# Graph layer with residual norm: the second batch's x turned by VectorE instead of TensorE, and the opening stage reordered

**Profile.** How to read it: one execution, slowest core, us unless ns; L and a number is a source line. 1 busy time by engine, 2 the same in 40 slices (tenths; PEclk the granted TensorE clock), 3 DMA queues, 4 the chain that set the end, 5 groups by cost and what they waited for, 6 DMA issues and landing times.

```text
span 339.4 us, 6857 instructions
## 1 busy us (share of the span) xinstructions
PE 329.1 (97%) x2344; PEld 307.8 (91%) x2344; DVE 263.5 (78%) x690; ACT 256.7 (76%) x604; POOL 247.3 (73%) x280
## 2 busy tenths in 40 slices
PE   7999999999999999999999999999999999999992
PEld 4779998999989999998999999899999989999992
DVE  4798898797878878687787868788787868777675
ACT  3586848789696987969698796969779695979741
POOL 3256987969687795978779597877959774777822
PEclk9999999999999999999999999999999999999997
DMA  8997729527656572866557376655526463222204
GB/s 204 257 194 154 166 83 186 147 83 171 165 125 162 147 179 74 165 176 126 158 147 168 90 164 176 127 156 148 133 64 155 126 124 95 95 64 62 64 1 124
DMA packets 85050, 45.83 MB, mean 135 GB/s; under 512 B 33299, under 2 KB 83223, under 8 KB 85016
## 3 DMA queue, kind: packets, MB, share of 16 engines
q1 hardware_dynamic: 82998, 44.09, 54.7%
q10 hardware_dynamic: 1954, 1.31, 1.5%
q0 software_dynamic: 64, 0.00, 0.0%
HBM read 36.97 MB, written 8.42 MB: 134 GB/s over the span
## 4 chain that ended last, share of the span: by engine, by line
PE 91%; DVE 4%; DMA 1%; ACT 1%; issue 1%; SPq 0%; POOLq 0%; DVEq 0%; ACTq 0%; POOL 0%
PE feat_ps L383 12%; PE feat_ps L385 12%; PE feat_ps L384 12%; PE hop_ps L465 9%; PE hop_ps L467 9%; PE hop_ps L466 9%; PE hop_ps L485 8%; PE hop_ps L482 8%; PE hop_ps L481 8%; DMA x_res<-in_x_dram 1%; DVE expo L770 1%; DVE h L800 1%; PE feat_ps L406 0%; DVE y L810 0%; DVE stats L817 0%
## 5 line engine op out<-in xcount | busy, mean ns | idle before, releaser
L981 POOL TENSOR_TENSOR alpha_low<-expo,alpha_high 128x512 fp32r<-128x512 f32 x64 | 85.8, 1362 | 8.6 <-DVE alpha_high L775 8.6
L383 PE MATMUL feat_ps<-w_high,xt_high 128*128 128x512 f32 (+1 forms) x246 | 83.9, 341 | 1.3 <-DVE g_low L762 0.8
L384 PE MATMUL feat_ps<-w_low,xt_high 128*128 128x512 f32 (+1 forms) x246 | 83.6, 340 | 0.0
L385 PE MATMUL feat_ps<-w_high,xt_low 128*128 128x512 f32 (+1 forms) x246 | 83.5, 340 | 0.0
L968 POOL TENSOR_TENSOR g_low<-g,g_high 128x256 fp32r<-128x256 f32 x60 | 51.8, 863 | 30.6 <-ACT g_high L615 30.2
L465 PE MATMUL hop_ps<-g_high,alpha_high 128*128 128x258 f32 x256 | 72.8, 284 | 0.0
L467 PE MATMUL hop_ps<-g_high,alpha_low 128*128 128x258 f32 x256 | 72.3, 282 | 0.0
L466 PE MATMUL hop_ps<-g_low,alpha_high 128*128 128x256 f32 x256 | 71.8, 280 | 0.0
L485 PE MATMUL hop_ps<-g_low,alpha_high 128*128 128x256 f32 x240 | 67.1, 279 | 0.0
L482 PE MATMUL hop_ps<-g_high,alpha_low 128*128 128x256 f32 x240 | 67.1, 279 | 0.0
L481 PE MATMUL hop_ps<-g_high,alpha_high 128*128 128x256 f32 x240 | 67.0, 279 | 0.0
(11 more groups left out here) (105 smaller groups left out, 697.6 us busy)
## 6 DMA issues: line engine op xcount, KB each, us to landing
a_blk<-in_adj_dram SPq DMA_DIRECT2D x62, 256.0 KB, 4.5
x_res<-in_x_dram SPq DMA_DIRECT2D x60, 128.0 KB, 2.5
out_dram<-y SPq DMA_DIRECT2D x60, 128.0 KB, 2.4
x_blk<-in_x_dram SPq DMA_DIRECT2D x56, 128.0 KB, 3.7
si_row<-si_nodes SPq DMA_DIRECT2D x13, 256.0 KB, 3.7
w_raw<-in_L_gnn_Wk_dram SPq DMA_DIRECT2D x3, 256.0 KB, 5.0
x_res<-in_x_dram ACTq DMA_DIRECT2D x4, 128.0 KB, 5.1
a_blk<-in_adj_dram ACTq DMA_DIRECT2D x2, 256.0 KB, 7.0
```

What stands on the lines that cost most here:

```text
L383: pe.matmul(ps, xh, w_high[:, dt, c0:c1], start=(dt == 0), stop=False)
L384: pe.matmul(ps, xh, w_low[:, dt, c0:c1], start=False, stop=False)
L385: mm = pe.matmul(ps, xl, w_high[:, dt, c0:c1], start=False, stop=(dt == DT - 1))
L981: pool.tensor_tensor(alpha_low[:, n.slot, j, :], expo[:, j, :], alpha_high[:, n.slot, j, :].bitcast(F32), ALU.subtract).then_inc(alpha_spl ...
```

**Starting point.**

| | before |
|---|---|
| time, median of 3 | 342.22 us (341.5 to 342.47) |
| profiled execution, its own time | 341.2 us |
| its span in the profile | 339.4 us |
| TensorE (PE) busy | 329.1 us, 97% |
| VectorE (DVE) busy | 263.5 us, 78% |
| ScalarE (ACT) busy | 256.7 us, 76% |
| GpSimd (POOL) busy | 247.3 us, 73% |

**Task.**

```python
Xw = X @ Wv + bv
sj = Xw @ aw[:d, 0]
si = Xw @ aw[d:, 0]
e = leaky_relu(sj[:, None, :] + si[:, :, None] + ab[0], negative_slope=0.2)
alpha_matrix = A * exp(e)
transition = alpha_matrix / (sum(alpha_matrix, axis=-1, keepdims=True) + 1e-12)
H = 0; Xk = X
for k in range(3):
    H = H + Xk @ Wk[k] + bk[k]
    Xk = einsum('bij,bjd->bid', transition, Xk)
out = layernorm(x + relu(H))          # per batch, all in float32
```

**Modification.** The x of the second batch is loaded in blocks (half of it by ScalarE's queue, earlier than the residual copy was) and turned by VectorE; ScalarE makes its high part from the turned copy and GpSimd its low part, in place of TensorE's turn and VectorE's subtraction. The residual copy of that batch is loaded later. The bias is summed right after the turn of the first x, and no longer between the two halves of the first features. The folded columns are split before the rest of w0, and VectorE makes the high part of the first half of w0. The low parts of the first batch's last two alphas go from GpSimd to VectorE. The order of VectorE's work from the first alpha to the first hop's exit changes, and in the second iteration two tiles of xw0 are kept ahead of the turn of the fifth x. The warm-up products go from 4, 2, 2 to 4, 4, 1.

```diff
--- before.py
+++ after.py
@@ -12,7 +12,7 @@
 SLOPE = 0.2
 SUM_EPS = 1e-12
 VAR_EPS = 1e-5
-WARM_UPS = (4, 2, 2)
+WARM_UPS = (4, 4, 1)
 
 
 Batch = namedtuple("Batch", "at pair slot")
@@ -172,7 +172,7 @@
         bias_dot_made = sem("bias_dot_made")
         bias_high_made = sem("bias_high_made")
         bias_split = sem("bias_split")
-        w0_high_made = sem("w0_high_made")
+        w0_high_made = [sem(f"w0_high_made{dt}") for dt in range(DT)]
         w0_split = sem("w0_split")
         folded_high_made = sem("folded_high_made")
         folded_split = sem("folded_split")
@@ -288,8 +288,8 @@
 
         @block.sync
         def _(sp):
-            def load_x(n):
-                for q in range(NQ):
+            def load_x(n, quarters=range(NQ)):
+                for q in quarters:
                     sp.dma_start(x_blk[q * Q:(q + 1) * Q, n.slot], x_d[n.at, q]).then_inc(x_loaded[n.slot], 16)
 
             def load_a(n, quarters=range(NQ)):
@@ -302,7 +302,7 @@
 
             def next_x(m):
 
-                sp.wait_ge(xt_turned, DT * (m.at - 1))
+                sp.wait_ge(xt_turned, DT * m.at)
                 if m.at + 2 < B:
                     load_x(batch(m.at + 2))
 
@@ -341,10 +341,11 @@
             for c, k in enumerate((2, 1)):
                 sp.dma_start(w_raw[:, :, c * D:(c + 1) * D], wk_d[k]).then_inc(wa_loaded, 16)
             load_a(FIRST, range(NQ // 2))
-            load_res(SECOND, range(NQ // 2))
+            load_x(SECOND, range(NQ // 2))
             load_x(THIRD)
             load_a(SECOND)
-            load_x(batch(3))
+            load_res(SECOND)
+            next_x(SECOND)
             sp.wait_ge(adj_turned, NT)
             load_a(THIRD)
             next_x(THIRD)
@@ -408,8 +409,6 @@
                         mm = pe.matmul(ps, xl, w_high[:, dt, WA:WA + WB], start=False, stop=(dt == DT - 1))
                         if dt == DT - 1:
                             mm.then_inc(featB_done, 1)
-                    if dt == 0:
-                        sum_bias()
 
             def first_features_a(dt):
 
@@ -434,7 +433,6 @@
             def turn_natural(n):
 
                 pe.wait_ge(res_loaded[n.slot], 16 * NQ)
-                after(pe, xt_split, DT * n.at)
                 for dt in range(DT):
                     for t in range(NT):
                         mm = pe.transpose(natural_bank(dt)[:, t * P:(t + 1) * P], x_res[:, n.slot, t, dt::DT],
@@ -548,6 +546,7 @@
             warm_up(WARM_UPS[1])
             pe.wait_ge(ident_made, 1)
             turn_natural(FIRST)
+            sum_bias()
             warm_up(WARM_UPS[2])
             pe.wait_ge(folded_split, 1)
             first_features_b()
@@ -556,8 +555,6 @@
             first_features_a(1).then_inc(featA_done, 1)
             for t in range(1, NT):
                 features_a(FIRST, t)
-                if t == 1:
-                    turn_natural(SECOND)
             pe.wait_ge(ones_made, 1)
             begin_hop1()
             for b in range(B):
@@ -568,11 +565,11 @@
         def _(act):
             def high_x(m, dt):
 
-                if m.at < 2:
-                    act.wait_ge(natural_turned, DT * m.at + dt + 1)
+                if m == FIRST:
+                    act.wait_ge(natural_turned, dt + 1)
                     source = natural_bank(dt)
                 else:
-                    act.wait_ge(xt_turned, DT * (m.at - 2) + dt + 1)
+                    act.wait_ge(xt_turned, DT * (m.at - 1) + dt + 1)
                     source = xt[:, dt, :]
                 if dt == 0:
                     after(act, featA_done, NT * (m.at - 2))
@@ -674,31 +671,30 @@
             act.copy(aw_row[:, :, :].rearrange("p m e -> p (m e)"), aw_ps).then_inc(aw_kept, 1)
             for q in range(NQ // 2, NQ):
                 act.dma_start(a_blk[q * Q:(q + 1) * Q, FIRST.slot], a_d[FIRST.at, q]).then_inc(a_loaded[FIRST.slot], 16)
-            high_x(FIRST, 0)
-            act.wait_ge(w0_loaded, 16)
-            for dt in range(DT):
-                act.copy(w_high[:, dt, WA:WA + D], w_raw[:, dt, WA:WA + D]).then_inc(w0_high_made, 1)
-            high_x(FIRST, 1)
-            act.wait_ge(dots_made, 2 * DT)
-            act.copy(w_high[:, :, WA + D:], w_raw[:, :, WA + D:]).then_inc(folded_high_made, 1)
+            for q in range(NQ // 2, NQ):
+                act.dma_start(x_blk[q * Q:(q + 1) * Q, SECOND.slot], x_d[SECOND.at, q]).then_inc(x_loaded[SECOND.slot], 16)
             act.wait_ge(bk_loaded, 16)
             act.wait_ge(ab_loaded, 16)
             act.wait_ge(bias_dot_made, 1)
             act.copy(bias_high[:, :], bias_rows[:, :]).then_inc(bias_high_made, 1)
-            for q in range(NQ // 2, NQ):
-                act.dma_start(x_res[q * Q:(q + 1) * Q, SECOND.slot], res_d[SECOND.at, q]).then_inc(res_loaded[SECOND.slot], 16)
+            act.wait_ge(dots_made, 2 * DT)
+            act.copy(w_high[:, :, WA + D:], w_raw[:, :, WA + D:]).then_inc(folded_high_made, 1)
+            high_x(FIRST, 0)
+            high_x(FIRST, 1)
+            act.wait_ge(w0_loaded, 16)
+            act.copy(w_high[:, 1, WA:WA + D], w_raw[:, 1, WA:WA + D]).then_inc(w0_high_made[1], 1)
+            act.wait_ge(bias_summed, 1)
+            act.copy(bias_row[:, :], bias_ps).then_inc(bias_sum_kept, 1)
             act.wait_ge(wa_loaded, 2 * 16)
             for dt in range(DT):
                 act.copy(w_high[:, dt, 0:WA], w_raw[:, dt, 0:WA]).then_inc(wa_high_made, 1)
-            act.wait_ge(bias_summed, 1)
-            act.copy(bias_row[:, :], bias_ps).then_inc(bias_sum_kept, 1)
             leaky(FIRST, 0)
             exponential(FIRST, 0)
+            high_g2(FIRST, 0)
             leaky(FIRST, 1)
-            exponential(FIRST, 1)
-            high_g2(FIRST, 0)
             high_x(SECOND, 0)
             high_x(SECOND, 1)
+            exponential(FIRST, 1)
             high_g2(FIRST, 1)
             leaky(FIRST, 2)
             exponential(FIRST, 2)
@@ -723,8 +719,8 @@
             def turn_x(m, dt):
 
                 if dt == 0:
-                    dve.wait_ge(x_loaded[m.slot], 16 * NQ * m.pair)
-                if m != THIRD:
+                    dve.wait_ge(x_loaded[m.slot], 16 * NQ * (m.pair + m.slot))
+                if m != SECOND:
                     dve.wait_ge(xt_split, DT * (m.at - 1) + dt + 1)
                 dve.transpose(xt[:, dt, :].rearrange("p (t q c) -> p q t c", q=NQ, c=Q),
                               x_blk[:, m.slot, :, dt::DT].rearrange("p (q t) c -> p q t c", t=NT)).then_inc(xt_turned, 1)
@@ -773,6 +769,14 @@
             def high_alpha(n, j):
                 alphas_made(dve, n, j)
                 dve.tensor_copy(alpha_high[:, n.slot, j, :], expo[:, j, :]).then_inc(alpha_high_made, 1)
+
+            def low_alpha(n, j):
+
+                dve.wait_ge(alpha_split, j)
+                dve.wait_ge(alpha_high_made, j + 1)
+                dve.tensor_tensor(alpha_low[:, n.slot, j, :], expo[:, j, :],
+                                  alpha_high[:, n.slot, j, :].bitcast(F32),
+                                  ALU.subtract).then_inc(alpha_split, 1)
 
             def leave_hop1(b, t):
 
@@ -840,10 +844,12 @@
                     return
                 make_alpha(n, 0)
                 if b == SECOND:
+                    keep_xw0(FOURTH, 0)
+                    keep_xw0(FOURTH, 1)
                     turn_x(FIFTH, 0)
                     turn_x(FIFTH, 1)
-                    for t in range(NT):
-                        keep_xw0(FOURTH, t)
+                    keep_xw0(FOURTH, 2)
+                    keep_xw0(FOURTH, 3)
                     turn_si(FOURTH)
                 make_alpha(n, 1)
                 if x and b != SECOND:
@@ -891,7 +897,7 @@
                                       ALU.subtract, ALU.mult).then_inc(last_normalised, 1)
 
             def low_w0(dt):
-                dve.wait_ge(w0_high_made, dt + 1)
+                dve.wait_ge(w0_high_made[dt], 1)
                 dve.tensor_tensor(w_low[:, dt, WA:WA + D], w_raw[:, dt, WA:WA + D],
                                   w_high[:, dt, WA:WA + D].bitcast(F32), ALU.subtract).then_inc(w0_split, 1)
 
@@ -916,11 +922,13 @@
                                              1.0, 0.0, ALU.mult, ALU.add,
                                              w_raw[:, dt, column:column + 1]).then_inc(dots_made, 1)
                     dve.wait_ge(dots_made, half * DT + dt + 1)
-            low_x(FIRST, 0)
-            low_w0(0)
             dve.wait_ge(folded_high_made, 1)
             dve.tensor_tensor(w_low[:, :, WA + D:], w_raw[:, :, WA + D:], w_high[:, :, WA + D:].bitcast(F32),
                               ALU.subtract).then_inc(folded_split, 1)
+            dve.wait_ge(w0_loaded, 16)
+            dve.tensor_copy(w_high[:, 0, WA:WA + D], w_raw[:, 0, WA:WA + D]).then_inc(w0_high_made[0], 1)
+            low_w0(0)
+            low_x(FIRST, 0)
             low_w0(1)
             low_x(FIRST, 1)
             dve.wait_ge(wa_high_made, 1)
@@ -931,25 +939,29 @@
```

(26 more changed lines are left out.)

**Forecast.** TensorE was taken as busy almost without a gap from 22 to about 330 us, with VectorE's chain limiting the early gain. 0.1 + 0.45, about 0.6 us, gave 341.6 us, range 340.3 to 343.0.

**After the run.** Run time stayed within half a per cent, up by 0.45%.

The changed kernel took 343.84 us (median of 22 executions, 340.49 to 344.61) against 341.84 us before (22 executions, 341.2 to 342.5): a ratio of 1.0045, 95% interval 1.0034 to 1.0056. It is slower by about 2 us or half a per cent. The forecast was 341.6 us, in a range of 340.3 to 343.0 us; it was reckoned from the median of three, 342.22 us, which is 0.4 us above the median of the 22.

What follows compares the result with a forecast made beforehand.

Steps and rivals of the forecast that it cites:

- an earlier first exit from the hop: First alpha to first hop's exit: 0.8 and 1.02 us saved, about 2.0 added; counted as 0.1 us gained.
- a wait before the third batch's features: TensorE's wait of 0.45 us for xw0 goes, because two xw0 tiles move ahead of two turns.
- TensorE's path in the opening: Before the first alpha: earlier splits, bias sum moved, second x's turns (1.11 us) gone; first alpha ready 0.8 us earlier.
- VectorE's chain: Before the first exit: limits TensorE's gain; two low alphas (about 0.69 us each) added, 1.02 us idle hides part.
- The named way to slower: GpSimd's two new subtractions stretch VectorE's work: first exit 2.3 us later, time 343.9 us; slower had 0.16.

Runs made afterwards that it cites:

- the new opening alone: Kernel before with warm-ups 4, 4, 1, bias summed behind the first x's turn, folded columns split first, VectorE making half of w0's high part: 341.82 us, ratio 0.9998.
- the x part alone: Changed kernel with the opening of the kernel before (warm-ups 4, 2, 2, old bias place and split order), second x still turned by VectorE: 342.09 us, ratio 1.0020.

**Why the prediction was wrong.**

**The main cause: TensorE's clock.** The changed kernel is slower by 2 us because ahead of its first hop's fourth tile, in the first 30 us or so, TensorE spends more time at its lower granted clock, 1.2 instead of 2.4 GHz. It does so in two ways. In 18 of 26 executions, by their mean clock, the level falls once more after its rise and before TensorE is done; in a trace it does so for 3.4 us, right behind two new waits, of 0.55 and 0.99 us, for the low part of the second x on GpSimd. And the clock can rise late in the opening, as it does in one of the two traces. Two executions of the changed kernel, of 340.49 and 344.35 us, differ by 1.5 us through the fall, about 1.8 us through the late rise, and 0.6 us because the first batch's x came later. From the start of that fourth tile to the end both take 311.0 us.

**The fall is shown by experiment.** With idle products that fill the two waits, and nothing else changed, no execution had the fall (every mean granted clock was at 0.995 or more, and the fall takes it to about 0.993 or less), and the kernel took 342.13 us instead of 343.9 us; its ratio to the kernel before went from 1.0045 and 1.0062 in two timings to 1.0011. That is 1.2 to 1.7 us of the 2 us. Traces agree: from the product behind the second wait to the hop's fourth tile it is 9.98 and 10.02 us in the two traces with the fall, and 8.50, 8.49 and 8.50 us in three without it, one of them with filled waits.

**The late rise is shown in traces only.** Of six executions of the changed kernel whose mean clock rules the fall out, five took 343.0 to 344.0 us and one 340.49 us, so a fall is not needed to lose the 2 us. In the execution of 340.49 us the clock had risen by 8.7 us; in one with filled waits, of 343.58 us, it rose at 15.5 us. No run held the rise early, so what a late rise costs in the median is not measured.

**Do both halves of the change have to meet?** That is likely, and not shown. With the new opening alone there is no wait for a low part, every mean clock rules the fall out, and the kernel took 341.82 us (ratio 0.9998). With the second x turned by VectorE and the old opening, the two waits were as long (0.53 and 0.99 us), the one trace showed no fall, and it took 342.09 us (ratio 1.0020); there eight of twelve mean clocks leave a fall open. The sum of the two is 1.0018, the whole change was at 1.0045 and 1.0062. But each part is known only to 0.2% either way, so the excess of 0.3 to 0.4% is not clear of noise.

**The step that failed** was to take the time of TensorE's products as given and to put the wait for GpSimd's new low parts at nothing. The prediction said that TensorE is busy almost without a gap, so that only waits count; it added 0.1 us for an earlier first exit from the hop and 0.45 us for a wait before the third batch's features, and got 0.6 us. What the runs showed in its place is a wait of 1.5 us on GpSimd, and products that take 0.42 instead of 0.28 us for 3.4 us behind it and, in one of the two traces, until 13.9 us in the opening (10.9 us in the trace of before). In the one execution in which the clock rose early and stayed up, the total came out: 340.49 us against 341.2 us of the profiled execution before, 0.7 us less. That was partly luck: the exit came 0.05 us later instead of 0.1 us earlier, and what lies behind it became 0.75 us shorter instead of 0.45 us.

**TensorE's path in the opening.** The prediction counted 0.8 us for an earlier first alpha. In the execution with the early rise it was 1.14 us (15.44 against 16.58 us), and with the opening alone and an early rise the hop's fourth tile came 1.3 us earlier. Of that about 0.6 us is the clock, by an estimate: six products that started 0.21 us apart in the trace of before and 0.12 us apart here. But that is not the usual case: eight of twelve executions of the opening alone were at 341.6 to 343.0 us and four at 339.5 to 340.5 us, and their median is no gain. A late rise, at 12.8 to 19.7 us, was traced in four executions of kernels with the new opening or the new warm-ups; until then a product of 258 columns took 0.42 us instead of 0.28 us.

**VectorE's chain.** The prediction had the first exit from the hop 0.1 us earlier; with the early rise the hop's fourth tile came 0.05 us later (29.46 against 29.41 us), with 0.86 us of wait for the exit. The chain was read rightly, and its two sides were both too small: in single traces the opening saved about 1.3 us and the x part alone lost 1.4 us.

**The wait for xw0 before the third batch's features** (0.45 us) went as forecast, in every trace that has the new order of xw0 and the turns. It had cost more than it said: in the trace of before the product behind it started 0.73 us after the one ahead of it, where the changed kernel has 0.12 us. From the hop's fourth tile to the end it is 311.0 us in all five traces in which VectorE turns the second x, and 311.7 to 311.8 us in the three others.

**The named way to slower** was GpSimd's work stretching VectorE's, which would have put the first exit 2.3 us later and the time at 343.9 us. That is the measured time, but by coincidence. One high part did take 1.38 instead of 0.43 us beside GpSimd, yet with the early rise the exit was only 0.05 us later, and the loss came from TensorE's clock.

**Still open** is what in the opening makes the rise late. The warm-up products 4, 4, 1 alone did it (342.57 us, a rise at 19.7 us in the slowest execution); with 4, 2, 2 and the rest of the change the rise was still at 12.8 us. One pattern stands in the traces and was not tested: in the five with the warm-ups 4, 4, 1, TensorE waited 0.23 and 0.30 us for the first batch's x where the clock was up by about 9 us, and 0.62, 0.66 and 0.92 us where it rose at 19.7, 15.5 and 13.9 us. One of these three (19.7 us) is without the change's earlier load of the second x, so that load is not needed for it. The Trainium skill (TensorE: Matmul & The Clock Gate, section "Part 1: The HAM clock gate") says that the rise of a cold clock varies from run to run of one kernel; the two traces of the changed kernel agree, with a rise by 8.7 us and one at 13.9 us. The kernel before spreads too, over 340.5 to 342.6 us in 75 executions of four timings, but less than the changed one with 340.5 to 344.6 us.

**What to carry to other kernels.**

A kernel that is bound by TensorE pays for a short wait twice when the clock falls behind it: look at the granted clock of the stretch after every new wait, and at the length of equal products in the opening, before adding up idle times. When executions of one kernel differ by more than usual, get a trace of an ordinary one; the first one here was the fastest of 22 and showed a gain. Two changes that are each harmless alone (0.9998 and 1.0020) need not be so together (1.0045), so time them together as well as apart.

**What the hardware showed that was not expected.**

Filling two waits with seven products that compute nothing made the kernel 1.2 to 1.7 us faster, measured against the kernel before. Equal waits (0.55 and 0.99 us, 0.53 and 0.99 us) were followed by a fall of the clock in two traces and by none in two others. And two more warm-up products early and one fewer later, with nothing else changed, spread the time over 340.8 to 345.1 us.
